# Expert products of a small ViT tower split into four 32-column tiles of the matmul array

## The chip, the cores and the metric

The kernel runs on all eight cores of one Trainium2 chip. Each core takes two of the sixteen images (98 tokens) and every weight; the cores exchange nothing. The time of a run is that of the slowest core, in microseconds (us). TensorE is the matmul engine (PE in the profile; PEld are its weight loads), VectorE is DVE, ScalarE is ACT, GpSimd is POOL, and SP issues the transfers.

## The reference, cut to what matters

A patch embedding, one attention layer and one mixture of experts follow one another. The change is in the experts alone:

```python
def _swiglu_ffn(x, wg, wu, wd):
    return jax.nn.silu(x @ wg) * (x @ wu) @ wd
# x: 98 tokens of a core x 128; every weight is 128 x 128, float32
for e in range(2):        # shared experts
    shared = shared + _swiglu_ffn(x, sWg[e], sWu[e], sWd[e])
for e in range(64):       # routed ones; gate is zero but for a token's top 6
    routed = routed + _swiglu_ffn(x, Wg[e], Wu[e], Wd[e]) * gate[:, e:e + 1]
out = shared + routed + x
```

All 66 experts are computed densely for all tokens, which is 198 float32 products for each core: 66 gate, 66 up and 66 down.

## The kernel before

All weights come to SBUF in six large transfers (`raw_w`), issued at the start behind the small inputs. TensorE first multiplies the patches, then runs the attention. Between those small steps `keep_clock` issues `FILL` bf16 products whose result nobody reads.

The experts are worked through in `UNITS`: unit 0 holds the two shared experts, fourteen units hold four experts, and the last five hold 2, 2, 2, 1 and 1. For each expert of unit n, TensorE runs `gate_up(n, i)` (two calls of `first_product`) and then one `down` of unit n - 2 (`LAG`). After the last gate and up it runs the downs of the last two units.

- Gate and up: the stationary operand is the weight (128 rows x 128 columns), the moving operand is `x2T` (128 x 98 tokens). The output has one hidden feature per partition and one token per column. A unit's gate products lie side by side in one PSUM bank, its up products in another, with a ring of three banks each (`RING`).
- Down: the stationary operand is the hidden state of one expert, `hid` (128 x 98 tokens), the moving operand is the down weight (128 x 128). The output has one token per partition.

A semaphore is raised by the last product of a unit (`p_gate`, `p_up`, `p_down`). ScalarE then computes the silu of a unit at once (line 403), VectorE multiplies it by up (`hidden`, line 607), and after the down products VectorE adds each expert's output times its gate to the sums (`add_down`, line 629).

One float32 product is recorded as two weight loads and two matmuls, in the order load, matmul, load, matmul. The records of line 779 (`first_product`) are therefore 264 and those of line 807 (`down`) 132. "Pass" below is one load and the matmul behind it.

The attention scores (lines 742 to 745) already use a part of the array for each product: four products with 32 rows each, at four row positions.

Of the kernel before, what the change touches and what calls it, by code (L numbers as in the profile page):

```python
# [26 lines left out]
TOK = IMAGES * SEQ  # L27
DIM = 128
# [27 lines left out]
assert LOAD_START[-1] == ALL_EXPERTS  # L56
RING = 3
DOWN_BANKS = (6, 7)
LAG = 2

FILL = (25, 3, 1, 9, 10, 9, 20, 8, 9, 24, 10)
# [41 lines left out]
def build(nc, embed_d, mats_d, gn_d, coord_d, pair_d, experts_d, out):  # L103
    with ExitStack() as ctx:
        def sb(name, shape, dt=F32):
            return ctx.enter_context(nc.sbuf_tensor(name, shape, dt))
# [5 lines left out]
        raw_w = sb("raw_w", [128, ALL_EXPERTS, WCOLS])  # L112
# [74 lines left out]
        hc2T = sb("hc2T", [DIM, TOK])  # L187
# [4 lines left out]
        x2T = sb("x2T", [DIM, TOK])  # L192
# [10 lines left out]
        hid = sb("hid", [128, RING, UNIT * TOK])  # L203
# [3 lines left out]
        ps = ctx.enter_context(nc.psum_tensor("ps", [128, 8, 512], F32))  # L207
# [45 lines left out]
        def slot(i):  # L253
            return slice(i * TOK, (i + 1) * TOK)

        def attended(half):

            return ps[0:TOK, (7, 3)[half], 0:HALF * (HD + 1)].rearrange("p (h d) -> p h d", d=HD + 1)

        def down_product(n, i):  # L260

            i = 0 if n == 0 else i

            bank = DOWN_BANKS[n % 2] if n < len(UNITS) - RING else n % RING
            return ps[0:TOK, bank, i * DIM:(i + 1) * DIM]
# [412 lines left out]
        def _(pe):  # L678
            mm = nc.tensor.matmul
# [8 lines left out]
            for k in range(KCHUNKS):  # L688
# [3 lines left out]
                last = mm(ps[:, 0, 0:TOK], chunk[:, TOK:], chunk[:, 0:TOK], start=(k == 0), stop=(k == KCHUNKS - 1))  # L692
# [4 lines left out]
               stop=True).then_inc(p_m, 1)  # L697
# [10 lines left out]
               stop=True).then_inc(p_man, 1)  # L708
# [3 lines left out]
               stop=True).then_inc(p_bias, 1)  # L712
# [29 lines left out]
            for t in range(TILES):  # L742
                tile = slice(t * ROW_TILE, (t + 1) * ROW_TILE)
                mm(ps[0:TOK, 3 + t, 0:TILE_HEADS * TOK], kT[tile, :], q_one[tile, :, :], start=True,  # L744
                   stop=True).then_inc(p_score, 1)
            pe.wait_ge(v_vcen, 1)
            for head in range(HEADS):
                if head % TILE_HEADS == 0:
                    pe.wait_ge(v_attn, head // TILE_HEADS + 1)
                half, i = divmod(head, HALF)  # L750
                last = mm(attended(half)[:, i, :], attn[:, head, :], val_cen[:, head, :], start=True, stop=True)  # L751
# [21 lines left out]
               stop=True).then_inc(p_turn_hc2, 1)  # L773
            keep_clock(4, FILL[10])

            def first_product(n, i, part, done):

                e, k = UNITS[n][i], n % RING
                ins = mm(ps[:, RING * part + k, slot(i)], raw_w[:, e, part * DIM:(part + 1) * DIM],  # L779
                         hc2T[:] if n == 0 else x2T[:], start=True, stop=True)  # L780
                if i == len(UNITS[n]) - 1:
                    ins.then_inc(done, 1)

            def gate_up(n, i):

                e = UNITS[n][i]
                if e in LOAD_START:
                    pe.wait_ge(in_experts[LOAD_START.index(e)], 16)
                for part, done, freed in ((0, p_gate, a_silu), (1, p_up, v_hid)):
                    if i == 0 and n >= RING:  # L790
                        pe.wait_ge(freed, n - RING + 1)
                    first_product(n, i, part, done)
# [5 lines left out]
            def down(n, i):  # L798

                e, last = UNITS[n][i], i == len(UNITS[n]) - 1  # L800
                if i == 0:
                    if n == 0:
                        pe.wait_ge(v_logit, 1)
                    pe.wait_ge(v_hid, n + 1)
                    if 2 <= n < len(UNITS) - RING:
                        pe.wait_ge(v_sum, sums_after[n - 2])
                ins = mm(down_product(n, i), hid[:, n % RING, slot(i)], raw_w[:, e, 2 * DIM:], start=(n > 0 or i == 0),  # L807
                         stop=(n > 0 or last))
                if last:
                    ins.then_inc(p_down, 1)  # L810


            pe.wait_ge(in_experts[0], 16)
            pe.wait_ge(a_hc2T, 1)
            first_product(0, 0, 0, p_gate)
            first_product(0, 0, 1, p_up)
            for i in range(1, SHARED):
                gate_up(0, i)
# [11 lines left out]
            for n in range(1, len(UNITS)):  # L830
                downs = list(range(len(UNITS[n - LAG]))) if n >= LAG else []
                for i in range(len(UNITS[n])):
                    gate_up(n, i)
                    for _ in range(len(downs) // (len(UNITS[n]) - i)):
                        down(n - LAG, downs.pop(0))
            for n in range(len(UNITS) - LAG, len(UNITS)):
                for i in range(len(UNITS[n])):
                    down(n, i)
# [48 lines left out]
```

## Time and profile before

| | before |
|---|---|
| median of 3 timed runs | 81.05 us (80.83 to 81.17) |
| span of the profiled execution, slowest core | 77.3 us |
| spans of the eight cores | 70.9 to 77.3 us |
| PE busy | 70.4 us (91%), 604 matmuls |
| PEld busy | 67.3 us (87%), 604 loads |
| DVE busy | 41.7 us (54%) |
| ACT busy | 19.0 us (25%) |
| read from HBM | 14.39 MB |

The span runs from the first to the last instruction of a core. No time is listed for the profiled execution by itself; the timed runs' median is 3.75 us above its span, which is what lies around the instructions. A matmul's record includes its way through the array, so that two neighbours overlap: the distance between starts, and not the mean duration, says what a matmul costs in a row of them.

### The profile page before, as it was taken

To read this page: it belongs to the slowest core of one execution; us is meant where nothing else is said; L and a number is where in the kernel's file an instruction comes from. 1 tells how busy PE (TensorE), PEld (TensorE's weight loads), DVE (VectorE), ACT (ScalarE), POOL (GpSimd) and SP (SyncE) were. 2 spreads that over 40 slices of the span, in tenths; PEclk is the share of its full clock that TensorE was granted. 3 is DMA by queue.
4 is the path that set the end of the run, shared out by engine and by line. 5 is a ranking of instruction groups with operands and counts; after the bars stand their busy time and mean duration, and the time that the engine had idled before them with its cause. 6 is when DMAs were issued, how large, how long until landed. Compare 5 with 4: busy or idle time off the path is not lost.

```text
span 77.3 us, 1585 instructions; the slowest of 8 cores (70.9 to 77.3 us)
## 1 busy us (share of the span) xinstructions
PE 70.4 (91%) x604; PEld 67.3 (87%) x604; DVE 41.7 (54%) x163; ACT 19.0 (25%) x47; POOL 6.8 (9%) x23
## 2 busy tenths in 40 slices
PE   5952999999969999999999999999999999999940
PEld 5751779799859999999999999999999999999930
DVE  1000526455575452334895477447744774499990
ACT  5100124103111441149722202220222022211300
POOL 3000602110206242000000000000000000000000
PEclk9998555555697555999999999999999999999999
DMA  0979999999999999999999987000000000000000
GB/s 2 247 121 228 289 264 343 315 334 362 314 362 334 348 305 334 362 314 305 353 353 343 372 277 285 10 0 0 0 8 0 0 0 0 0 4 4 0 0 26
DMA packets 2089, 14.53 MB, mean 188 GB/s; under 512 B 243, under 2 KB 1207, under 8 KB 1314
## 3 DMA queue, kind: packets, MB, share of 16 engines
q1 hardware_dynamic: 2082, 14.44, 59.5%
q8 instruction: 4, 0.07, 0.3%
q14 instruction: 3, 0.02, 0.1%
HBM read 14.39 MB, written 0.05 MB: 187 GB/s over the span
## 4 chain that ended last, share of the span: by engine, by line
PE 85%; DMA 7%; DVE 2%; SPq 2%; issue 1%
PE ps L779 37%; PE ps L807 18%; PE ps L684 14%; DMA embed_in<-in_embed 7%; PE ps L751 2%; SPq L272 2%; DVE sums L629 1%; PE ps L692 1%; PE ps L696 1%; PE ps L711 1%; PE ps L724 1%; PE ps L710 1%; PE ps L744 1%; PE ps L767 1%; PE ps L722 1%
## 5 line engine op out<-in xcount | busy, mean ns | idle before, releaser
L779 PE MATMUL ps<-x2T,raw_w 128*128 128x98 f32 x256 | 36.7, 270 | 0.0
L779 PEld LDWEIGHTS ps<-x2T,raw_w 128*128 128x128 f32 x256 | 33.1, 192 | 0.1
L807 PE MATMUL ps<-raw_w,hid 128*98 128x128 f32 x132 | 24.1, 274 | 0.0
L629 DVE SCALAR_TENSOR_TENSOR sums<-ps,gate,sums 98x128 f32<-98x128 f32 x63 | 17.8, 344 | 10.8 <-PE ps L807 10.6
L807 PEld LDWEIGHTS ps<-raw_w,hid 128*98 128x98 f32 x132 | 16.5, 167 | 0.0
L684 PE MATMUL ps<-const-bfloat16-1.0 128*128 128x128 bf16 x128 | 15.0, 304 | 0.8 <-PEq L880 0.8
L403 ACT ACTIVATE silu<-ps 128x392 f32<-128x392 f32 (+2 forms) x19 | 8.4, 445 | 28.5 <-PE ps L779 28.5
L684 PEld LDWEIGHTS ps<-const-bfloat16-1.0 128*128 128x128 bf16 x128 | 13.6, 147 | 1.5 <-issue 1.4
L607 DVE TENSOR_TENSOR hid<-silu,ps 128x392 f32<-128x392 f32 (+2 forms) x20 | 9.6, 482 | 1.4 <-ACT silu L403 1.2
L692 PE MATMUL ps<-embed_in 128*128 128x98 f32 x12 | 2.4, 323 | 2.5 <-DMA embed_in<-in_embed 2.5
L692 PEld LDWEIGHTS ps<-embed_in 128*128 128x128 f32 x12 | 1.8, 210 | 3.1 <-DMA embed_in<-in_embed 3.1
L457 DVE SCALAR_TENSOR_TENSOR xT<-ps,embed_in 128x98 f32<-128x98 f32 x1 | 0.3, 319 | 7.0 <-PE ps L692 7.0
L344 ACT ACT_TABLE_LOAD x3 | 3.8, 1283 | 0.8 <-PEq L880 0.8
L751 PEld LDWEIGHTS ps<-val_cen,attn 98*98 98x98 f32 x16 | 1.5, 166 | 0.9 <-issue 0.9
L300 POOL TENSOR_TENSOR rstd<-var_eps,half_neg 98x1 f32<-98x1 f32 x3 | 1.7, 561 | 5.9 <-DVE row_sq L424 5.9
L751 PE MATMUL ps<-val_cen,attn 98*98 98x17 f32 x16 | 1.5, 238 | 0.6 <-DVE attn L537 0.6
L347 ACT ACTIVATE embed_in<-ps 128x128 f32<-128x128 f32 x1 | 0.3, 278 | 7.0 <-PE ps L696 7.0
L537 DVE TENSOR_TENSOR attn<-ps,decay 98x196 f32<-98x196 f32 x4 | 1.2, 354 | 0.9 <-PE ps L744 0.9
L598 DVE COPY x2T<-ps 128x98 f32<-128x98 f32 x1 | 0.3, 259 | 2.5 <-PE ps L821 2.5
L407 ACT ACT_TABLE_LOAD x1 | 1.3, 1283 | 0.0
L347 ACT ACTIVATE g_sum<-ps 98x4 f32<-98x4 f32 x2 | 0.3, 174 | 3.7 <-PE ps L751 3.7
L441 DVE SCALAR_TENSOR_TENSOR decay_bit<-pair,gam 98x49 f32<-98x49 f32 x5 | 1.2, 261 | 0.0
(144 smaller groups left out, 53.0 us busy)
## 6 DMA issues: line engine op xcount, KB each, us to landing
raw_w<-in_experts SPq DMA_DIRECT2D x5, 2304.0 KB, 29.4
raw_w<-in_experts SPq DMA_DIRECT2D x1, 1152.0 KB, 9.1
embed_in<-in_embed SPq DMA_DIRECT2D x2, 226.0 KB, 3.1
pair<-in_pair SPq DMA_DIRECT2D x1, 263.4 KB
mats<-in_mats SPq DMA_DIRECT2D x1, 226.0 KB, 6.1
embed_in<-in_embed SPq DMA_DIRECT2D x1, 140.5 KB, 5.6
embed_in<-in_embed SPq DMA_DIRECT2D x1, 113.0 KB, 4.1
gn<-in_gn SPq DMA_DIRECT2D x1, 98.0 KB
```

The lines of the kernel that those rows point to most:

```text
L272: sp.dma_start(embed_in[:, cols], embed_d[:, cols]).then_inc(loaded, 16)
L300: nc.gpsimd.tensor_tensor(rstd[:, stage:stage + 1], var_eps[:, stage:stage + 1], half_neg[:], ALU.pow).then_inc(g_rstd_ready, 1)
L344: nc.scalar.activation(warm[:, 4 + i:5 + i], warm[:, 0:1], function).then_inc(a_warm, 1)
L403: nc.scalar.activation(silu[:, n % RING, unit_cols(n)], source, ACT.Silu).then_inc(a_silu, 1)
L407: nc.scalar.activation(prob[:, 0:EXPERTS], logit[:], ACT.Exp).then_inc(a_exp, 1)
L607: nc.vector.tensor_tensor(hid[:, k, cols], silu[:, k, cols], ps[:, RING + k, cols], ALU.mult).then_inc(v_hid, 1)
L629: ins = nc.vector.scalar_tensor_tensor(out=own, in0=down_product(n, i), scalar=weight, in1=own, op0=ALU.mult, op1=ALU.add)
L684: mm(ps[:, bank, 0:DIM], filler, filler, start=True, stop=True)
L692: last = mm(ps[:, 0, 0:TOK], chunk[:, TOK:], chunk[:, 0:TOK], start=(k == 0), stop=(k == KCHUNKS - 1))
L751: last = mm(attended(half)[:, i, :], attn[:, head, :], val_cen[:, head, :], start=True, stop=True)
L779: ins = mm(ps[:, RING * part + k, slot(i)], raw_w[:, e, part * DIM:(part + 1) * DIM], hc2T[:] if n == 0 else x2T[:], start=True, stop=True)
L807: ins = mm(down_product(n, i), hid[:, n % RING, slot(i)], raw_w[:, e, 2 * DIM:], start=(n > 0 or i == 0), stop=(n > 0 or last))
```

## The change

Each gate and up product becomes four, one for each 32 columns of the weight, with the same moving operand. Their outputs go to partitions 0 to 31, 32 to 63, 64 to 95 and 96 to 127 of the same PSUM columns. Each down product becomes four by tokens: 32, 32, 32 and 2 stationary columns, and each of the four streams the whole down weight. A start partition of the output that is a multiple of 32, with at most 32 rows, places a product in one of four column tiles of the array. The order of the products, the semaphores and all other engines' programs stay; the last of the four raises the semaphore.

```diff
+COL_TILE = 32
+WEIGHT_COLS = [slice(c, c + COL_TILE) for c in range(0, DIM, COL_TILE)]
+TOKEN_COLS = [slice(c, min(c + COL_TILE, TOK)) for c in range(0, TOK, COL_TILE)]
...
                 e, k = UNITS[n][i], n % RING
-                ins = mm(ps[:, RING * part + k, slot(i)], raw_w[:, e, part * DIM:(part + 1) * DIM],
-                         hc2T[:] if n == 0 else x2T[:], start=True, stop=True)
+                moving = hc2T[:] if n == 0 else x2T[:]
+                for rows in WEIGHT_COLS:
+                    first = part * DIM + rows.start
+                    last = mm(ps[rows, RING * part + k, slot(i)], raw_w[:, e, first:first + COL_TILE], moving, start=True,
+                              stop=True)
                 if i == len(UNITS[n]) - 1:
-                    ins.then_inc(done, 1)
+                    last.then_inc(done, 1)
...
-                ins = mm(down_product(n, i), hid[:, n % RING, slot(i)], raw_w[:, e, 2 * DIM:], start=(n > 0 or i == 0),
-                         stop=(n > 0 or last))
+                for toks in TOKEN_COLS:
+                    ins = mm(down_product(n, i)[toks, :], hid[:, n % RING, i * TOK + toks.start:i * TOK + toks.stop],
+                             raw_w[:, e, 2 * DIM:], start=(n > 0 or i == 0), stop=(n > 0 or last))
                 if last:
                     ins.then_inc(p_down, 1)
```

## Rows read from the trace of the kernel before

**Rows 1.** The page: busy time by engine, share of the span, instructions.

```profile
PE 70.4 (91%) x604; PEld 67.3 (87%) x604; DVE 41.7 (54%) x163; ACT 19.0 (25%) x47; POOL 6.8 (9%) x23
```

**Rows 2.** Busy time in stretches of core 4, granted clock, DMA share, GB/s.

```profile
20.00:25.00 5.00, 4.40 (x53) 3.98 (x52) 3.02 (x15) 0.58 (x4) 1.50 (x4) 0.84 0.99 346
...
45.00:50.00 5.00, 5.00 (x49) 5.00 (x48) 3.05 (x10) 1.00 (x2) 0.00 (x0) 1.00 0.57 195
50.00:55.00 5.00, 5.00 (x49) 5.00 (x49) 3.05 (x11) 0.99 (x2) 0.00 (x0) 1.00 0.00 0
```

**Rows 3.** The chain that ended last, from the first expert product on.

```profile
31.02 0.92 PE ps L779 x8
32.42 3.32 PE ps L779 x28
35.96 0.42 PE ps L779 x4
...
45.60 0.42 PE ps L779 x4
46.24 0.42 PE ps L779 x4
...
73.45 0.45 PE ps L807 x4
```

**Rows 4.** Groups by line and shape: busy, mean ns, idle before.

```profile
L779 PE MATMUL ps<-x2T,raw_w 128*128 128x98 f32 x256 | 36.7, 270 | 0.0
L779 PE MATMUL ps<-hc2T,raw_w 128*128 128x98 f32 x8 | 1.1, 280 | 0.0
L807 PE MATMUL ps<-raw_w,hid 128*98 128x128 f32 x132 | 24.1, 274 | 0.0
```

**Rows 5.** The chain from 20 us: scores (196 moving columns), then lines 751 (17).

```profile
20.96 0.60 PE ps L744 x8
...
22.08 1.53 PE ps L751 x16
```

**Rows 6.** Timeline around the four row-tiled score products.

```profile
20.89 0.18 PEld L744 LDWEIGHTS ps<-q_one,kT 32*98 32x98 f32 x4
20.89 0.42 PE L744 MATMUL ps<-q_one,kT 32*98 32x196 f32 x4
```

**Rows 7.** First pairs in short windows (third to 0.855): length, PE, PEld busy (records).

```profile
0.80:0.83 0.03, 0.00 (x0) 0.01 (x1) 1.00 0.00 0
0.80:0.84 0.04, 0.00 (x0) 0.02 (x1) 1.00 0.00 0
0.80:0.85 0.06, 0.01 (x1) 0.04 (x2) 1.00 0.00 0
```

**Rows 8.** Timeline: a load and matmul behind two waits, at 5.8 and 22.05 us.

```profile
5.82 0.46 PE L692 MATMUL ps<-embed_in 128*128 128x98 f32 x2 [0.69 <-DMA embed_in<-in_embed]
5.82 0.30 PEld L692 LDWEIGHTS ps<-embed_in 128*128 128x128 f32 x2 [0.86 <-DMA embed_in<-in_embed]
...
22.05 0.25 PEld L751 LDWEIGHTS ps<-val_cen,attn 98*98 98x98 f32 x2 [0.89 <-issue]
22.08 0.23 PE L751 MATMUL ps<-val_cen,attn 98*98 98x17 f32 x1 [0.60 <-DVE attn L537]
```

**Rows 9.** The chain of core 0: bf16 products at the full clock.

```profile
23.89 1.41 PE ps L684 x24
```

**Rows 10.** DMA queues, whole span and 20 to 22 us: packets, MB, share.

```profile
q8 instruction: 4, 0.07, 0.3%
q14 instruction: 3, 0.02, 0.1%
...
q1 hardware_dynamic: 48, 0.66, 96.6%
q8 instruction: 1, 0.02, 3.0%
```

**Rows 11.** Timeline of the end, core 4.

```profile
73.93 1.13 DVE L629 SCALAR_TENSOR_TENSOR sums<-ps,gate,sums 98x128 f32<-98x128 f32 x4
75.09 0.29 DVE L675 TENSOR_TENSOR out_sb<-sums 98x128 f32<-98x128 f32 x1
```

## The prediction

> **What bounds the kernel now.** I read the page first, then the stretches of 5 us, then the chain. The page says that TensorE is busy for 91% of the span and VectorE for 54% [rows 1]. From 45 to 55 us the stretches show PE and PEld full, about 49 passes in 5 us, VectorE at 3.05 of 5 us, the clock at 1.00, and transfers gone after 50 us [rows 2]. The chain confirms it: from 31.02 to 73.9 us it is expert products one after another, with no idle time before lines 779 and 807 [rows 3, 4]. So the expert stage is 43 of 77.3 us, and it is bound by the rate at which TensorE takes passes.
>
> What is that rate? Two neighbouring experts start 46.24 - 45.60 = 0.64 us apart [rows 3]. An expert is three products, six passes, so a pass costs 107 ns and a product 214 ns. All 198 products come to 42.4 us, which is the stage but for 0.5 us at its start.
>
> Why 107 ns? Both shapes cost the same: 128 stationary and 98 moving columns (gate, up), 98 stationary and 128 moving (down). 107 ns over 128 is 0.84 ns per column, about two cycles of the 2.4 GHz level. As a check, 98 stationary with 17 moving columns would be 82 ns by this, and sixteen take 1.53 us, 96 ns with the end of the last one in it [rows 5]. I read it so: load and stream overlap, and the longer sets the pass. For gate and up that is the load; its stream of 98 columns alone would be 82 ns. For down it is the stream.
>
> **The change, part by part.** Nothing is removed but the one wide product; per product there are now four loads, four streams, twice: 8 passes or 16 instructions for what were 2 passes or 4 instructions.
>
> (a) The loads. 32 columns cost 32 x 0.84 = 27 ns. Side by side in four tiles they are hidden at once; one after another they are the 107 ns of before. Between nothing and 107 ns the pass of gate and up then costs 82 ns (the stream) to 107 ns. That is at best 25 ns x 264 passes = 6.6 us saved.
>
> (b) The streams. Each tile streams all 98 (down: all 128) columns. Side by side: 82 and 107 ns per pass. One after another: 4 x 82 and 4 x 107. The nearest rows are the scores: four row tiles, each 98 stationary and 196 moving columns. Four loads and four matmuls start together at 20.89, and eight matmuls, each 196 x 0.84 = 165 ns of stream, take 0.60 us and not 1.3 [rows 5, 6]. I take "side by side" for column tiles too, though the rows show it for row tiles alone. Down then gains nothing: its stream was the longer part and stays 128 columns long. Even the tile with 2 tokens streams 128.
>
> (c) The issue. This is the part that no row prices for a long series. To keep gate and up at 82 ns per pass TensorE must be handed 8 load-and-matmul pairs in 164 ns, one in 20 ns; to stay at 214 ns, one in 26.8 ns. Now it is handed one in 107 ns. From below: the score pairs came from a filled queue, all four in under 0.03 us [rows 6], under 7 ns a pair. From above: 24 bf16 pairs at the full clock take 1.41 us, 58.6 ns each [rows 9], although those are held by their 128 columns. Between them stand the rows in which the queue was empty. At the start of the kernel the first load starts at 0.82, the second between 0.84 and 0.855, and the matmul between them at 0.85 [rows 7]: 20 to 35 ns for a pair. After the wait at 22.05 the matmul starts 0.03 us behind its load, whereas after the wait at 5.82, where both had long been queued, they start together [rows 8]. So 0.03 us is what the matmul took to be handed over, with the next load at once behind it. I take 32 ns for a pair, because an empty queue is the state that a fourfold issue would bring about. A product is then 8 x 32 = 256 ns instead of 214, for gate, up and down alike: 42 ns x 198 = 8.3 us more.
>
> (d) Waits in an empty queue. Today TensorE's waits at the head of a unit are taken while the queue is full, and cost nothing. With the queue empty each costs the time to refill: the chain shows 0.03 us from load to matmul after such a wait [rows 8]. With two waits for each of 20 units I take 0.06 x 20 = 1.2 us; bounds 0 and 2.4.
>
> (e) The program. Instructions are fetched: four packets of 0.07 MB on queue 8 in the whole span, one of them among 48 large ones [rows 10]. With 198 x 12 = 2376 more instructions, TensorE's part grows about threefold. I take it as hidden, since the fetch is 3% of the engines in its stretch and the expert stage has free transfers from 50 us on; if it isn't, the slower cases below get likelier.
>
> (f) What waits for TensorE. VectorE and ScalarE keep their programs. If TensorE gets faster, VectorE is next: 3.05 us in 5 [rows 2] becomes 3.05 in 4.2, still under. If it gets slower, they idle more. The end behind the last product (sums 1.13 us, output 0.29 us [rows 11]) stays.
>
> **The sum.** 8.3 + 1.2 = 9.5 us more. On the profiled span: 77.3 to 86.8 us. The timed median lies 3.75 us above that span, and nothing in the change touches what lies around the instructions, so 81.05 + 9.5 = 90.6 us.
>
> A rule of the Trainium skill gives another sum. TensorEngine Tiling (Array Packing), section Performance Considerations, puts about 60 cycles on each matmul on trn2. By it eight matmuls of a product, at 25 ns each, would take 200 ns, and the sum would be the second form of the first rival. The scores speak against its being a bound across tiles, since four of them start inside 0.03 us [rows 6], and no row shows it for a long series.
>
> **The rivals.**
>
> *Issue is no bound, and column tiles run side by side (faster).* If a pair is handed over in under 20 ns, gate and up take 164 ns and down 214. That is 81.05 - 6.6 = 74.4 us. At 25 ns a pair, gate and up take 200 ns: 132 x 14 ns = 1.9 us saved, 79.2 us. For it: the scores [rows 6], and that 20 ns is inside what the start of the kernel allows [rows 7]. Against it: the 0.03 us behind a wait [rows 8]. It decides at 26.8 ns a pair. Chance 0.33. The sentence above on the 60 cycles is the 79.2 us form of it.
>
> *The loads go one after another and everything else is free (no change).* 4 x 27 = 107 ns per pass, as before: 81.0 us. It needs a pair at just under 26.8 ns as well. Chance 0.07.
>
> *Two passes of a tile hold up the next tile.* In program order the second pass of tile 0 stands before the first of tile 1, and it can't stream before the first pass of its tile is through. If TensorE starts matmuls strictly in order, each tile costs one stream: 4 x 82 = 328 ns for gate and up, 4 x 107 = 428 ns for down. 132 x 114 ns + 66 x 214 ns = 29.2 us more, 110 us. Against it: among the scores, which have the same order, four matmuls start together although each has a second pass [rows 6]. For it: they are row tiles, with different rows to read. Chance 0.09. TensorE: Matmul & The Clock Gate, Part 3 (The mechanism), says that matmuls start strictly in order and that loads overlap only where the rows differ; the score rows contradict the first half, and no row here shows the second.
>
> *Streams one after another, or the pair at the pace of the bf16 fill.* At 58.6 ns a pair, a product takes 469 ns: 255 ns x 198 = 50 us more, 131 us. With streams wholly one after another gate and up take 8 x 82 = 656 ns, down 856: 100 us more, 181 us. For it: nothing but that no long series denser than 58.6 ns is in the trace. Chance 0.15 for both.
>
> **How the numbers follow.** The forecast's own case is a pair at 28 to 40 ns: 8 x 28 = 224 ns gives +2.0 us and 8 x 40 = 320 ns gives +21 us, with 0 to 2.4 us of waits, so 83 to 104 us; chance 0.36, the largest. Its predicted value is 90.6 us. The range reaches over the faster rival (74.4 us) and the one at 110 us, from 74.4 to 111 us, and leaves out the 0.15 above it. A change of 0.5% is 0.4 us, about what a measurement of this kernel can tell from none. Faster: 0.33; within 0.5%: 0.07; slower: 0.36 + 0.09 + 0.15 = 0.60.
>
> **What would show it.** Read the chain's distance between two experts: 0.77 us is my case, 0.54 the faster rival, 0.64 no change, 1.08 the held-up tiles. If the issue is the bound, PE starts will be evenly spaced at about 30 ns in gate and down alike, whatever the 98 or 128 moving columns, and load and matmul start 0.03 us apart. If streams are the bound, down will be slower than gate by 128 to 98. Side by side or not shows in four first matmuls of a product starting inside one stream. Most likely to make the prediction wrong is the 32 ns: it comes from two moments, not a series, and 5 ns less turns the sign.

## The result and the profile after

| | before | after |
|---|---|---|
| median, same chip | 81.06 us (80.83 to 81.17) | 90.83 us (89.88 to 91.99) |
| ratio, 95% interval | | 1.112 (1.093 to 1.131) |
| span of the profiled execution, slowest core | 77.3 us | 88.8 us (its own time 90.59 us) |
| TensorE matmuls | 604 | 1792 |
| instructions fetched on queue 8 | 0.07 MB in 4 packets | 0.23 MB in 14 packets |

The medians are of all runs, the ratios of those runs alone in which no die was in its slower state, so that 90.83 / 81.06 is a little more than 1.112. The kernel became 9.8 us slower by the medians, and 9.5 had been forecast. The number is right, and most of its reasons are not: that the two meet is luck. The page of the changed kernel, its first line of busy time and its queue of TensorE's instructions (they answer to [rows 1, 10]):

```profile
PE 73.6 (83%) x1792; PEld 67.1 (76%) x1792; DVE 41.7 (47%) x163; ACT 19.1 (22%) x47; POOL 6.8 (8%) x23
...
q8 instruction: 14, 0.23, 1.0%
```

TensorE is not fuller but emptier, 83% instead of 91%. If the issue of each pair had been the bound, its starts would be evenly spaced. The chain that ended last shows something else (they answer to [rows 3]):

```profile
33.85 2.02 issue
35.87 0.38 PE ps L785 x8
...
40.24 0.43 PE ps L785 x15
40.67 2.31 issue
...
47.84 1.96 issue
...
66.70 0.26 PE ps L785 x12
67.25 0.26 PE ps L785 x12
67.99 0.69 issue
...
71.82 0.90 issue
...
75.91 0.69 issue
...
79.80 0.74 issue
```

Between two stops an expert takes 67.25 - 66.70 = 0.55 us, where it took 0.64 before. That is the pace of the faster rival, whose sum was 0.54. Against it stand stops in which TensorE waits for nothing that the profile shows: three of about 2 us up to 50 us, six of 0.4 to 0.9 us afterwards. The stop at 40.67 us stands behind the 15th of the 16 gate and up passes of an expert, where the program has no wait for a semaphore. Five stretches from one restart to the next, and two in which the clock matters (columns as in [rows 2]):

```profile
35.87:42.98 7.11, 4.80 (x127) 4.56 (x128) 1.91 (x10) 1.60 (x4) 0.00 (x0) 0.76 0.99 324
42.98:49.80 6.82, 4.86 (x127) 4.59 (x126) 3.19 (x10) 0.50 (x1) 0.00 (x0) 0.75 0.68 238
49.80:60.90 11.10, 10.73 (x381) 10.48 (x382) 5.48 (x18) 1.99 (x4) 0.00 (x0) 0.85 0.02 4
64.84:68.68 3.84, 3.15 (x128) 2.93 (x128) 1.59 (x5) 0.99 (x2) 0.00 (x0) 1.00 0.01 4
68.68:72.72 4.04, 3.14 (x127) 2.92 (x127) 2.77 (x10) 0.50 (x1) 0.00 (x0) 1.00 0.02 4
35.00:55.00 20.00, 14.86 (x408) 14.35 (x411) 7.45 (x28) 3.47 (x6) 0.00 (x0) 0.74 0.64 212
55.00:60.00 5.00, 5.00 (x226) 5.00 (x222) 3.19 (x10) 1.18 (x3) 0.00 (x0) 1.00 0.01 3
```

Four of the five hold 126 to 128 matmuls and as many loads, some 256 instructions, and the queue of instructions moved one packet in each; the third, from 49.80 to 60.90 us, holds 381 and 382, and three packets. The line below is that of 64.84 to 68.68 us; 0.23 MB in 14 packets is 16 KB each:

```profile
q8 instruction: 1, 0.02, 1.5%
```

So TensorE's stops lie where a packet of its own program ends, and at nearly every such place. In the long stretch two of the three packets brought no stop. TensorE had worked there at half the clock at first, where a packet lasts 5.8 us (256 / 48 x 1.08), longer than the 3.9 us between two restarts of the quiet time; I read it so that the packets got ahead, which no run tests. What the weights change is when a packet starts to move: in this trace it starts 4.7 and 4.3 us behind the restart while they load (at 40.6 and 47.3 us) and 1.4 to 1.6 us behind it later (at 62.5, 66.4 and 70.1 us). From the start of the packet to TensorE's restart it is 2.2 to 2.6 us in both times.

From 35 to 55 us the mean granted clock is also only 0.74, which is 1.2 GHz for about half of the time; before the change it was 1.00 in the stage:

```profile
31.00:75.00 44.00, 43.37 (x402) 43.02 (x400) 29.39 (x100) 12.00 (x25) 0.00 (x0) 1.00 0.39 131
```

The half-clock pieces lie behind the three long stops of this core (on the other cores there are one to three): an expert there takes 52.91 - 51.83 = 1.08 us.

```profile
51.83 0.36 PE ps L785 x10
...
52.91 0.36 PE ps L785 x10
```

### The profile page after: what moved, and what is told of

It is laid out like the page before. It is cut to its first block, busy times and chain, and to the rows that moved or that the text cites. A ratio compares the mean times of both kernels' runs of the same rounds, so it can differ in the third digit from the quotient of the medians.

```text
span 88.8 us, 3961 instructions; the slowest of 8 cores (85.1 to 88.8 us)
## 1 busy us (share of the span) xinstructions
PE 73.6 (83%) x1792; PEld 67.1 (76%) x1792; DVE 41.7 (47%) x163; ACT 19.1 (22%) x47; POOL 6.8 (8%) x23
## 4 chain that ended last, share of the span: by engine, by line
PE 77%; issue 12%; DMA 5%; SPq 1%; DVE 1%
PE ps L785 28%; PE ps L814 22%; PE ps L687 12%; DMA embed_in<-in_embed 5%; PE ps L754 2%; SPq L275 1%; PE ps L695 1%; PE ps L699 1%; PE ps L714 1%; PE ps L727 1%; PE ps L713 1%; PE ps L747 1%; PE ps L770 1%; DVE sums L632 1%; PE ps L725 1%
## 5 line engine op out<-in xcount | busy, mean ns | idle before, releaser
L785 PE MATMUL ps<-x2T,raw_w 128*32 128x98 f32 x1024 | 39.6, 267 | 7.2 <-issue 7.2
L785 PEld LDWEIGHTS ps<-x2T,raw_w 128*32 128x32 f32 x1024 | 34.8, 120 | 5.3 <-issue 5.1
L814 PE MATMUL ps<-raw_w,hid 128*32 128x128 f32 (+1 forms) x528 | 35.2, 294 | 3.3 <-issue 3.2
L814 PEld LDWEIGHTS ps<-raw_w,hid 128*32 128x32 f32 (+1 forms) x528 | 21.1, 112 | 8.2 <-issue 7.9
L695 PE MATMUL ps<-embed_in 128*128 128x98 f32 x12 | 3.5, 449 | 0.3 <-DMA embed_in<-in_embed 0.2
L695 PEld LDWEIGHTS ps<-embed_in 128*128 128x128 f32 x12 | 2.8, 322 | 1.1 <-DMA embed_in<-in_embed 1.1
```

The lines of the kernel that those rows point to most:

```text
L785: last = mm(ps[rows, RING * part + k, slot(i)], raw_w[:, e, first:first + COL_TILE], moving, start=True, stop=True)
L814: ins = mm(down_product(n, i)[toks, :], hid[:, n % RING, i * TOK + toks.start:i * TOK + toks.stop], raw_w[:, e, 2 * DIM:], start=(n > 0 or ...
```

## The experiments

The theory after the first look, called the fetch theory below: 48 instructions per expert use up TensorE's program faster than it can be brought. The rivals are the issue of each pair (my step c), column tiles that lose time themselves, and weights that land late. All ten kernels ran on chips on which the kernel before takes 78.3 to 78.9 us instead of 81.06; each number is compared with the runs beside it.

**Gate and up alone in tiles of 32 (gu32).**

```diff
-                for toks in TOKEN_COLS:
-                    ins = mm(down_product(n, i)[toks, :], ...)
+                ins = mm(down_product(n, i), hid[:, n % RING, slot(i)], raw_w[:, e, 2 * DIM:], ...)
```

> Gate and up in four tiles of 32 columns, down wide as before: 36 instead of 48 instructions per expert. Fetch theory (TensorE stops every 256 instructions until the next block of its program has come, about 5.2 us after the last request while the weights load and 3.9 us later; between stops an expert takes 0.54 us): a block lasts 7.1 experts, 3.85 us, so three or four stops of about 1.4 us up to 49 us and hardly any after it: 5 us of stops and perhaps 2 us of half clock against 6.6 us gained, 79 to 82 us. Issue theory (32 ns for each load-and-matmul pair, my prediction's step c): 256 ns for gate and up, 214 for down, 0.73 us an expert and 86 to 87 us.

Measured: 95.8 us (95.25 to 96.56), before 78.28. No theory had this. The chain of gu32 from 60 us:

```profile
60.75 0.47 PE ps L785 x16
61.23 0.39 PE ps L813 x2
61.62 0.47 PE ps L785 x16
```

An expert takes 0.87 us, 0.32 more than with all three in tiles of 32, although it has fewer instructions, and its chain has one stop of 2.96 us and none after it: at this pace a packet of program lasts 6.2 us (256 / 36 x 0.87), long enough.

**Down alone in tiles of 32 (down32).** The same edit the other way round.

> Only down in four tiles: 24 instructions per expert. Fetch theory: an expert stays at 0.64 us (down is bound by its 128 moving columns), a block of 256 instructions lasts 6.8 us, longer than a fetch, so no stop: 81 us. Issue theory: 42 ns more for each of 66 downs, 83.8 us. If streams of different column tiles were not side by side, 109 us.

Measured: 97.08 us (96.3 to 97.23), before 78.28. Again none of the three. Experts are 0.97 us apart instead of 0.64, 0.33 us too long:

```profile
59.85 0.62 PE ps L782 x4
60.47 0.35 PE ps L811 x5
60.82 0.62 PE ps L782 x4
```

**Gate and up in tiles of 64, down wide (gu64).** `COL_TILE = 64`, and down as in gu32.

> Gate and up in two tiles of 64 columns, down wide: 20 instructions per expert. Fetch theory: load 54 ns under a stream of 82 ns, an expert at 0.54 us, a block lasts 6.9 us, no stop: 81.05 - 6.6 = 74.4 us. Issue theory: four pairs of 32 ns are 128 ns, under the 164 ns of the streams, also 74.4 us. If a change between tiled and wide products empties the array (twice an expert), it is slower than the kernel with all products in 64 by 132 times that cost.

Measured: 91.16 us (90.15 to 91.29), before 78.28. Experts are 0.88 us apart:

```profile
59.85 0.49 PE ps L785 x8
60.34 0.39 PE ps L813 x2
60.73 0.49 PE ps L785 x8
```

This expectation had named the cause as a condition: changes between tiled and wide products. The next kernel has the same tiles without such changes.

**All three in tiles of 64 (all64).**

```diff
-COL_TILE = 32
+COL_TILE = 64
```

> All three products in tiles of 64 (down 64 and 34 tokens): the code of the change with one number changed, 24 instructions per expert. Fetch theory: the same work per expert as with tiles of 32, 0.54 us, and a block lasts 5.8 us, so stops of at most 0.5 us in the loading time and none later: 74.4 to 76 us. If column tiles themselves were the loss, it would be slower than before too.

Measured: 75.88 us (74.32 to 76.34), before 78.28. It is the first that beats the kernel before, and 15.3 us under gu64, which differs only in its wide down. By the distances 0.88 and 0.55 us a change costs 0.165 us. gu64 has 115 changes in its loops (no down stands among the first two units' products, and the small last units have several downs in one place), so the times give 15.3 / 115 = 0.13 us each. The distances are the better measure, as the times also hold what all64 loses elsewhere, such as the stops in the trace of its second run below.

**The changed kernel beside the next three (all32).**

> The changed kernel itself, on the chip and beside the runs of the next three. Fetch theory: as in its trace, stops of 2.2 to 3 us at about 33, 40 and 47 us, six of about 1 us later, an expert at 0.55 us between stops; some 12% over the kernel before.

Measured: 90.77 us, ratio 1.151 (1.138 to 1.164). The long stops are longer in this execution: the chain has 3.80 us at 30.01, 2.86 at 38.61 and 3.37 at 46.32. The changed kernel takes the same on both chips, though the kernel before doesn't: here the change costs 12.1 us and not 9.8, further from the forecast of 9.5.

**The weights left out (quiet32).**

```diff
+KEPT_LOADS = 2
+KEPT = LOAD_START[KEPT_LOADS]
...
-            for i in range(len(LOADS)):
+            for i in range(KEPT_LOADS):
...
-                    ... raw_w[:, e, first:first + COL_TILE] ...
+                    ... raw_w[:, e % KEPT, first:first + COL_TILE] ...
```

> The changed kernel with only the first two weight loads (18 experts) issued; every later product reads the weights of expert e modulo 18, so most of the routed part is left out and the output differs. The program of TensorE is as long and its experts take as long. If a stop is a fetch of instructions that stands behind the weight loads, the stops at 33 to 47 us shrink from 2.2 us or more to about the 1 us of the later ones, the half-clock stretches behind them go, and the time falls by 3 x 1.3 us and up to 5 us of clock: 82 to 86 us. If the stops have nothing to do with the transfers they stay as they are and the time with them, 90 us. If weights landing late were the stop, they go altogether: 78 us.

Measured: 79.63 us (79.27 to 80.25), ratio to before 1.018 (1.008 to 1.028). That is 11.1 us under all32, more than expected. Its stops, read in the chain from 40 to 52 us:

```profile
40.22 0.52 issue
43.90 0.28 issue
47.32 0.52 issue
51.04 0.30 issue
```

and the whole stage in one stretch:

```profile
30.00:75.00 45.00, 40.37 (x1590) 36.92 (x1589) 29.21 (x100) 11.87 (x25) 0.00 (x0) 1.00 0.02 5
```

The long stops are gone and the short ones stay, every 3.5 us, so both halves of the theory hold: the stops belong to the program, and the weight transfers lengthen them. The clock is 1.00 throughout. The kernel also leaves out TensorE's waits for the later four loads, so by itself it would not rule out weights that land late as a part of the long stops. The place of those stops does: TensorE waits for weights only ahead of experts 6, 18, 30, 42 and 54, and in the trace of the changed kernel the three long stops stand behind about 136, 263 and 390 matmuls of the stage, where experts 6 and 18 begin behind 96 and 368.

**Fewer changes between tiled and wide (gu64grp).** The loop of gu64, with a unit's downs behind all its gates and ups:

```diff
                 for i in range(len(UNITS[n])):
                     gate_up(n, i)
-                    for _ in range(len(downs) // (len(UNITS[n]) - i)):
-                        down(n - LAG, downs.pop(0))
+                while downs:
+                    down(n - LAG, downs.pop(0))
```

> Gate and up in tiles of 64, down wide, but all downs of a unit behind all its gates and ups, not one behind each expert: two changes between tiled and wide per unit (some 38 in all) instead of two per expert (some 130). Switch theory (0.165 us for each change, from 0.88 against 0.55 us an expert): 90 or so changes fewer are 15 us, 91.2 - 15 = 76 us. If the mixed kernels lose their time to something in the wide down itself, nothing changes: 91 us.

Measured: 78.11 us (77.54 to 79.36), ratio 0.995 (0.990 to 1.000). 13 us of gu64's loss are gone with its changes; expected were 15. The loops have 115 and 35 changes, 80 fewer and not 90 or so, and 80 x 0.165 is 13.2 us. The chain:

```profile
53.58 1.50 PE ps L785 x32
55.08 1.04 PE ps L813 x8
56.12 1.50 PE ps L785 x32
```

A unit of four takes 2.54 us. Four experts at 0.55 are 2.20, which leaves 0.34 us for two changes, 0.17 each. The price of a change is shown twice, from two orders of the same products.

**All in tiles of 64 again (all64b).**

> All three products in tiles of 64 again, for an interval (a new profile too). Fetch theory: no stop over 0.5 us, an expert at 0.55 us at the full clock, about 3% under the kernel before.

Measured: 75.26 us (74.25 to 75.76), ratio 0.955 (0.944 to 0.966). The chain around 60 us, and two stops that were longer than expected:

```profile
42.58 0.99 issue
...
49.62 0.51 issue
...
60.39 0.34 PE ps L785 x8
60.72 0.22 PE ps L814 x4
60.94 0.34 PE ps L785 x8
```

**Shorter packets of weights (small32, small64).**

```diff
-LOADS = [6, 12, 12, 12, 12, 12]
+LOADS = [6] + [4] * 15
```

> The changed kernel with the weights in 16 transfers of 4 experts (6 KB in a row per partition) and a first of 6, instead of five of 12 (18 KB). If an instruction fetch is late because it stands behind long packets of weights in the DMA engines, shorter ones let it in earlier: the stops at about 30, 38 and 46 us go from 3 to 4 us towards the 1 us of the quiet time, 84 to 88 us. If it is the engines being full at all, whatever the packet, they stay: 90 to 91 us.

> The kernel with all products in tiles of 64 and the same shorter transfers. With long packets as the cause, its stops under the loads (1.2 and 0.8 us in the last profile) go and it gains up to 2 us, 73 to 74 us. Otherwise as before, 75.3 us.

Measured: small32 90.48 us, ratio 1.152 (1.140 to 1.163), no different from all32; small64 75.67 us, ratio 0.967 (0.956 to 0.979), no better than all64b. Three stops stay in small32's chain. They are shorter than all32's, but no shorter than the 2.02, 2.31 and 1.96 us of the changed kernel's first trace, whose rows are long. A packet of program starts 4.6 and 4.9 us behind the restart here, as late as there.

```profile
34.28 2.41 issue
41.49 2.29 issue
48.64 2.24 issue
```

The length of a row of weights isn't what delays the fetch. What in the busy transfer engines delays it stays open. The trace of small64 says less. Both stops are gone from its chain, as expected of shorter rows, but they are absent from the chain of all64 too, which has long rows. The time is that of all64b all the same, and the granted clock is 0.82, between the two levels, while the weights load:

```profile
38.00:54.00 16.00, 16.00 (x296) 16.00 (x294) 10.29 (x34) 2.99 (x6) 0.00 (x0) 0.82 0.69 237
```

What sets the clock to this value is not shown.

## Why the prediction was right in its number and wrong in its reason

- The bound and its pace, and the reading that the longer of load and stream sets the pass: right. With 54 ns loads (64 columns) and with 27 ns loads (32 columns) an expert takes the same 0.55 us, so the stream had become the bound in gate and up, and down gained nothing, as steps (a) and (b) said. Four column tiles do stream side by side. Two passes of a tile don't hold up the next tile, or an expert would be at 1.08 us at the full clock.
- Step (c), 32 ns for the handing over of a load-and-matmul pair: wrong, and this carried 8.3 of the 9.5 us. That another loss of about the same size stood in its place is luck. At the full clock 24 pairs go by in 0.55 us, 23 ns each, and tiles of 64 with half the pairs are no quicker, so even 23 ns is no bound of the issue. The 0.03 us behind a wait [rows 8] was the delay of a first pair in an empty queue, not a pace. The prediction called this figure its weakest, "from two moments, not a series", and it was that.
- Step (d), 1.2 us of waits in an empty queue: not seen. In the changed kernel's trace ten experts in a row, from 54.2 to 59.8 us, lie 0.56 us apart, with the heads of at least two units among them.
- Step (e), the fetch of the program at nothing: wrong, and this is where the time went. The working was there: the program grows threefold. What was left out is time for a packet against time to use it up. A stretch with one packet and 254 or 256 records lasts 3.84 to 4.04 us when nothing else is moved and 6.8 to 7.1 us while the weights load, whereas those records are worked off in 256 / 48 x 0.55 = 2.9 us. "3% of the engines" [rows 10] measured its share and not its delay.
- The sum as measured, on the profiled executions. Experts: (0.64 - 0.55) x 66 = 5.9 us less. Stops in the chain: 2.02 + 2.31 + 1.96 + 0.36 + 0.76 + 0.69 + 0.90 + 0.69 + 0.74 = 10.4 us. A stop also lays open the last matmul's 0.27 us, of which 0.08 would be seen in a row of them: 9 x 0.19 = 1.7 us. Half clock: a mean of 0.74 over 20 us is 10.4 us at 1.2 GHz, in which up to 5.2 us are lost. That is up to 11.4 us. The expert stage grew from 42.9 us (31.02 to the end of the last product at 73.9) to 55.9 us (30.02 to 85.9), by 13.0 us. About 1.6 us stay unplaced. The terms are not independent: where the next packet sets the length of a stretch, a slower clock only makes the stop at its end shorter. Full clock alone would therefore not have given back 5.2 us. In the times, all32 against quiet32 puts 11.1 us on the weight transfers, by longer stops and the lower clock together.
- The rival "issue is no bound" was right in its mechanism, but its 74.4 us needed the program to arrive. Tiles of 64 are that rival come true: 24 instructions per expert, a packet of program lasts 5.9 us, and the time is 4.5% under before. On the first chip that would be 77.4 us against its 74.4, so some 3 us of it are missing. Its two stops (1.5 us) are half of them. Another 0.5 us is TensorE's wait before its first down product, which starts at 36.90 us. The chain leads back from there over VectorE to a table load of ScalarE (1.28 us at 32.71 us); the slower kernel before has no idle time ahead of its downs [rows 4].
- Runtime: NRT & Kernel Launch, Instruction fetch mechanics, in the Trainium skill says that an engine's program is refilled in 16 KiB blocks of 256 instructions, and that the refill is mostly hidden. The traces agree with the first (14 packets for 0.23 MB, one for each 254 to 256 records). They agree with the second for the kernel before (4 packets and no stop), and contradict it for 48 instructions per 0.55 us.
- TensorEngine Tiling (Array Packing), Key Properties, in the Trainium skill says that a change of the tiling mode drains TensorE. The runs agree that such a change costs time, and give the price, 0.16 to 0.17 us here; that it is a draining they don't show by themselves. The price explains why splitting all three products is better than splitting one or two: 90.8 against 95.8 and 97.1 us.

## What to carry to other kernels

Splitting a product into column tiles pays where the weight load is longer than the stream, and only down to where the load is hidden: two tiles of 64 gave all that four of 32 gave between stops, at half the instructions. Count TensorE's instructions against time: here 256 of them had to last about 4 us, and longer while the transfer engines were full. Keep one tile shape for the whole loop, or group the products by shape.

## What the runs showed that was not expected

- A stop of TensorE for its own program took up to 3.80 us (in the chains read here) while the weights were loading and 0.2 to 0.9 us when nothing else moved; rows of 6 instead of 18 KB left it as it was.
- A change between 128-column products and products in 64 or 32 columns costs 0.16 to 0.17 us in float32.
- After such long stops the granted clock fell to the 1.2 GHz level (0.74 as a mean of 20 us). In the kernel without the weight transfers, which has no long stop, it was 1.00. With all products in tiles of 64 it was 0.81 to 0.82 for a time, with and without long rows of weights.
- A series of float32 pairs for alternating column tiles ran at 23 ns a pair.
